# Second stage of a decoder layer: two normalisations on ScalarE, output biases on TensorE, FP4 rounding constant in one bit operation, h quantised as one row of 704

## The chip, the cores and the metric

One Trainium2 chip, all 8 cores. Each core runs the same program on its own eighth of the batch, and nothing is exchanged between cores. The metric is the device time of the slowest core, in microseconds (us). Engines are named as in the profile: PE (TensorE), PEld (its weight loads), DVE (VectorE), ACT (ScalarE), POOL (GpSimd), SP (SyncE, here the DMA queue). Each engine runs its own list of instructions in order and waits on semaphores.

## The reference, cut to what matters

```python
x = _layernorm(x + self_attention(x))        # 16 heads of 16, output product @ Wo.T + bo
x = _layernorm(x + cross_attention(x, ctx))  # output product @ Wout.T + bout, no bias on q, k, v
x = _layernorm(x + ffn(x))

def fp4_quant_dequant(x):                    # blocks of 16 along the last dimension
    scale = max(max|x| / 6, 1e-12)
    q = GRID[searchsorted(MID, |x / scale|)] * sign(x) * scale   # GRID 0, .5, 1, 1.5, 2, 3, 4, 6
def ffn(x):                                  # weights are quantised too
    xq = quant(x)
    h = silu(xq @ gate.T) * (xq @ up.T)      # 704 columns
    return quant(h) @ down.T
```

x is 128 x 128 x 256; _layernorm subtracts the mean and divides by sqrt(variance + 1e-5), with no weights.

## The kernel before

Each core takes 16 tiles of 128 tokens by 256 columns. A first stage does the self attention of all tiles and writes it to DRAM; it also quantises the FFN's weights on the way. The second stage, which the change is about, is a software pipeline of 20 steps. In step r five tiles are at work: o = r (output product of the self attention, residual, first normalisation, x1), sc = r - 1 (queries and scores of the cross attention), cx = r - 2 (its context, output product, residual, second normalisation, x2, and the quantisation of x2 to xq), ga = r - 3 (gate and up products, silu, quantisation of h) and dn = r - 4 (down product, residual, third normalisation, output). All five are at work in steps 4 to 15; step 16 has no o, 17 no sc, 18 no cx, 19 only dn. The order of the work on each engine is written out by hand: one loop over r for each engine, and semaphores between them count tiles. An engine that waits in one place holds back all that stands behind it.

Parts that matter here:

- PE, step r: turn of x1 (L346), first half of the attention product (L334), turn of the attention rows, second half, projection of q (L280), turn of xq (tile ga, waits for xq_split), turn of the context ct (tile cx, L340; it signals tok_b), by_token for wo_o (L288), gate_up(0) (L294, 12 products of 352 columns: gate and up of h's first half), turn of ctx, gate_up(1), by_token for wo_n (L288), first scores of pair 0, turns of the quantised h, first scores of pair 1, down product (L463), products and shifts of the scores.
- ACT, step r: copies xt_b, xq_high, ct_b, cn_o (copy_normalised, L701), xt_c (xqt, L724), the queries q, the high part of h's first half, tanh of gate 0, cn_n, tanh of gate 1, the high part of h's second half, hqt, mt, v, then the normalisation of x1 (L757: r_o times rstd_o plus shift_o), its high part, and the exponentials.
- DVE, step r: context times inverted denominators (L955), y_sb for the tile of the step before (output, L1096: normed, L1034), low part of the queries (L920), r_o (L1022) and its statistics (L1026 over columns, L1030 for mean and variance), silu products of both halves of h (L1087, L1093), r_n, maxima of the scores of pair 0 (L943), statistics of r_n, maxima of pair 1, x2 (normed, L1034), and then the quantisation of x2, interleaved with that of h's first half: block maxima (L1043), nudge (L1048), reciprocal (L1053), scales (L1056), division (L1061), exponents (L1065), constants (L1070), addition (L1074), take-off (L1205), and the product that gives xq (L1210). Behind xq come the addition for h's first half, all of h's second half, and between them r_f = down product + x2 with its statistics (output_sum, half_stats, stats), and last the denominators of the next tile (L949, which waits for tok_b).
- POOL, step r: the low parts of the quantised h (L844), rsqrt_var (L813 variance + eps, L814 power -0.5) for o with the two steps of shift_o (L855, L856), rsqrt_var for n, the low part of x1 (L865), xb_n = x1 + bout (L867), xb_o = x + bo of the next tile (L819), the low part of xq (L874), dequantise(0) (take-off L835, product L837), rsqrt_var for f, dequantise(1).
- SP, step r: x and the attention rows of tile r + 2, then the output of tile dn.

Rounding to the FP4 grid is done by adding and taking off a large constant whose exponent follows that of the value: exponents masks the exponent bits, constants forms max(that, 1) times ROUND_HALF.

Of the kernel before, what the change touches and what calls it, by code (L numbers as in the profile page):

```python
# [14 lines left out]
P = 128  # L15
# [21 lines left out]
EXPONENT = 0x7F800000  # L37
ROUND_HALF = 1.5 * 2.0 ** 22
XT_LOAD = 4
# [13 lines left out]
for _name, _width in (("ident", P), ("parity", 2), ("gates", 4), ("bq_bk", 2 * D), ("bv", D), ("bias", 2 * P),  # L53
# [11 lines left out]
    "x_in0 x_in1 att_in0 att_in1 cn_ps_o cn_o wo_o xb_o stat_o rstd_o shift_o x1 x1_high x1_split xt_ps_b xt_b "  # L65

    "mem_in0 mem_in1 mem_in2 mem_in3 mem_high mem_split kv_ps kv_high k_low q_ps_b q_b q_low_b v_b max_ps_b0 max_ps_b1 max_b0 max_b1 mt_ps_b mt_b "
    "score_b0 score_b1 exp_b0 exp_b1 pv_b ct_b tok_b ctxn_b cn_ps_n cn_n wo_n xb_n stat_n rstd_n "

    "x2_norm xq_c xq_high xq_split xt_ps_c xt_c gate0 up0 gate1 up1 tanh0 tanh1 h0 h1 rnd0 rnd1 hf0 hf1 hh0 hh1 hq0 hq1 "  # L70
    "ht_ps0 ht_ps1 ht0 ht1 down_c stat_f rstd_f y y_out0 y_out1 "
# [4 lines left out]
def build(nc, xt, x, ctxt, w_self, w_cross, w_ffn, small, out):  # L76
# [3 lines left out]
    with es:  # L80
# [31 lines left out]
        bias_kq = sb("bias_kq", [P, P])  # L112
        neg_half = sb("neg_half", [P, 1])
# [33 lines left out]
        xb_o = sb("xb_o", [P, D])  # L147
        x1 = sb("x1", [P, D])
        x1_16 = sb("x1_16", [P, 2, D], F16)
        xb_n = sb("xb_n", [P, 3, D])  # L150
# [19 lines left out]
        hs = sb("hs", [P, 2, 3, HALF // BLK])  # L170
# [49 lines left out]
        def _(sp):  # L220
# [35 lines left out]
            for r in range(STEPS):  # L256
                nxt = r + 2
                if nxt < TILES:
                    sp.wait_ge(s["xb_o"], r + 1)
# [11 lines left out]
        def _(pe):  # L271
# [14 lines left out]
            def by_token(to, lhs, w):  # L286
                for c in range(KC):
                    ins = pe.matmul(to[:, 0:D], lhs[:, c, :], w[:, c, :], start=(c == 0), stop=(c == KC - 1))  # L288
                return ins
# [157 lines left out]
            pe.wait_ge(s["wt_split"], PIECES)  # L447
            keys_values("attention")
            for r in range(STEPS):
# [51 lines left out]
                if o is not None:  # L501
# [3 lines left out]
                    by_token(bank[1], no.cn, wself[:, 3, :, :]).then_inc(s["wo_o"], 1)  # L505
# [11 lines left out]
                if cx is not None:  # L517
                    pe.wait_ge(s["cn_n"], cx + 1)
                    by_token(bank[2], nb.cn, wcross[:, 3, :, :]).then_inc(s["wo_n"], 1)
# [41 lines left out]
        def _(act):  # L561
# [121 lines left out]
            for r in range(STEPS):  # L683
# [13 lines left out]

                def copy_normalised(t, n, src, tile):
# [43 lines left out]
                if dn is not None:  # L742
                    for part in range(2):
# [3 lines left out]
                           .then_inc(s["ht" + str(part)], 1)  # L747
                if sc is not None:
# [4 lines left out]
                if o is not None:  # L753
                    at_least(act, "x1_split", o)
                    at_least(act, "xb_n", o)
                    act.wait_ge(s["shift_o"], o + 1)
                    act.activation(x1[:, :], no.r[:, :], ACT.Identity, bias=no.shift[:, 0:1], scale=no.rstd[:, 0:1])\  # L757
                       .then_inc(s["x1"], 1)
                    act.wait_ge(s["x1"], o + 1)
                    at_least(act, "xt_ps_b", o)  # L760
                    act.activation(x1_16[:, 0, :], x1[:, :], ACT.Copy).then_inc(s["x1_high"], 1)
                    if o == 0:
                        copy_keys_values("first x1")
                if sc is not None:
                    exponentials(a, "b", 0, sc)
                    exponentials(a, "b", 1, sc)

        @block.gpsimd
        def _(pool):
# [41 lines left out]
            def rsqrt_var(t, n, tile):  # L811
                pool.wait_ge(s["stat_" + n], tile + 1)
                link(pool.tensor_tensor(t.var[:, :], t.mv[:, 1:2], eps[:, :], ALU.add))  # L813
                pool.tensor_tensor(t.rstd[:, :], t.var[:, :], neg_half[:, :], ALU.pow).then_inc(s["rstd_" + n], 1)  # L814

            def add_bias(tile):
                pool.wait_ge(s["x_in" + str(tile % 2)], 16 * (tile // 2 + 1))
                at_least(pool, "stat_o", tile)
                pool.tensor_tensor(xb_o[:, :], x_o[:, tile % 2, :], bo_row, ALU.add).then_inc(s["xb_o"], 1)  # L819
# [7 lines left out]
            low_of_mem(0, 2)  # L827
            add_bias(0)
            low_of_mem(2, 11)
            for r in range(STEPS):  # L830
                o, sc, cx, ga, dn = (tile_of(r, stage) for stage in range(5))

                def dequantise(half, tile):
                    pool.wait_ge(s["rnd" + str(half)], tile + 1)
                    link(pool.tensor_tensor(tg[:, half, :], tg[:, half, :], hm[:, half, :], ALU.subtract))  # L835
                    at_least(pool, "hh" + str(half), tile)
                    pool.tensor_tensor(blocks(hq[:, half, :]), blocks(tg[:, half, :]), spread(hs[:, half, 0, :]),  # L837
# [12 lines left out]
                if o is not None:  # L850
                    rsqrt_var(no, "o", o)

                    pool.wait_ge(s["rstd_o"], o + 1)
                    at_least(pool, "x1", o)
                    link(pool.tensor_tensor(no.shift[:, :], no.mv[:, 0:1], no.rstd[:, :], ALU.mult))  # L855
                    pool.tensor_tensor(no.shift[:, :], no.shift[:, :], neg_one[:, 0:1], ALU.mult)\  # L856
                        .then_inc(s["shift_o"], 1)
                    if o == 0:
                        low_of_mem(11, 12)
                if cx is not None:  # L860
                    rsqrt_var(nb, "n", cx)
                if o is not None:
                    pool.wait_ge(s["x1_high"], o + 1)
                    at_least(pool, "xt_ps_b", o)
                    pool.tensor_tensor(x1_16[:, 1, :], x1[:, :], x1_16[:, 0, :], ALU.subtract).then_inc(s["x1_split"], 1)  # L865
                    at_least(pool, "stat_n", o - 2)
                    pool.tensor_tensor(xb_n[:, o % 3, :], x1[:, :], bout_row, ALU.add).then_inc(s["xb_n"], 1)  # L867
                    if o + 1 < TILES:
                        add_bias(o + 1)
# [7 lines left out]
                if dn is not None:  # L877
                    rsqrt_var(nf, "f", dn)
# [453 lines left out]
```

## Time and profile before

| | us |
|---|---|
| three runs of the kernel before | 528.22, 529.25, 538.66 |
| median | 529.25 |
| profiled execution, span of the slowest core (core 3) | 528.2 |
| spans of the other cores in it | 518.9 to 526.3 |
| busy on core 3: PE, PEld, DVE, ACT, POOL | 432.5, 326.3, 419.5, 311.9, 215.2 |

The profiled execution's time is that of its slowest core, 528.2 us. Busy times are unions over the span; a matmul's end is modelled, so a busy PE is not PE at its peak. Of the 40 slices of the span (13.2 us each), DVE is busy two to four tenths from 145 to 211 us, around the change from the first stage to the second, and nine tenths or more from 238 us to the last two slices.

### The profile page before, as it was taken

The page shows a single profiled execution, that of the slowest core. Times are in us where ns is not written, and L with a number is a line of the kernel's source. Part 1 is how long each engine was busy: PE and PEld are TensorE (multiplying, and loading weights), DVE is VectorE, ACT ScalarE, POOL GpSimd, SP SyncE. Part 2 cuts the span into 40 slices and gives each one's busy share as a digit, 9 for nine tenths or more (in the row PEclk, how much of TensorE's full clock was granted, in tenths as well). Part 3 has the DMA queues.
Part 4 walks back from the last instruction along what each step waited for, and adds up shares of the span by engine and source line. Part 5 has one row for each costly group of instructions (what it writes and reads, how often), then busy time and mean ns, then how long its engine had stood idle before and what let it go on. Part 6 is the DMA issues. An engine that isn't in the chain of part 4 may idle for free.

```text
span 528.2 us, 17749 instructions; the slowest of 8 cores (518.9 to 528.2 us)
## 1 busy us (share of the span) xinstructions
PE 432.5 (82%) x6052; PEld 326.3 (62%) x6052; DVE 419.5 (79%) x1025; ACT 311.9 (59%) x579; POOL 215.2 (41%) x351
## 2 busy tenths in 40 slices
PE   2788888888878978888888879879889887987875
PEld 2667667676757866665666556566566565655543
DVE  3778778888644234689999999999999999999793
ACT  2597898889968655445554644555555465454231
POOL 2231231312111343325546645645655664563341
PEclk9798999999989979799999999999999999988989
DMA  7920111100351210000001001101101100000000
GB/s 207 306 82 11 13 23 13 23 12 13 45 148 12 52 31 22 22 2 22 3 31 33 12 21 33 32 2 31 32 2 32 32 12 3 12 12 1 12 11 22
DMA packets 42328, 19.04 MB, mean 36 GB/s; under 512 B 34048, under 2 KB 40192, under 8 KB 42112
## 3 DMA queue, kind: packets, MB, share of 16 engines
q1 hardware_dynamic: 42240, 17.90, 13.6%
q8 instruction: 51, 0.84, 0.7%
q14 instruction: 37, 0.30, 0.2%
HBM read 13.70 MB, written 4.19 MB: 34 GB/s over the span
## 4 chain that ended last, share of the span: by engine, by line
issue 26%; DVE 24%; PE 20%; ACT 17%; POOL 8%; DMA 2%; DVEq 1%; ACTq 1%; POOLq 0%; SPq 0%
ACT scores L599 5%; DVE mx L943 5%; ACT e L574 5%; PE work L280 4%; PE scores L294 4%; PE work L340 2%; DMA small_sb<-small 2%; POOL hq L837 2%; DVE q L920 2%; POOL tg L835 2%; POOL xq L874 2%; ACT q L564 2%; PE work L294 2%; DVE hh L1087 1%; POOL rstd_f L814 1%
## 5 line engine op out<-in xcount | busy, mean ns | idle before, releaser
L943 DVE TENSOR_REDUCE mx<-scores 128x8 f32<-128x1024 f32 x64 | 77.3, 1211 | 19.5 <-PE scores L307 19.5
L574 ACT ACTIVATE e<-scores 128x1024 f32<-128x1024 f32 x64 | 64.8, 1021 | 5.0 <-PE scores L324 5.0
L294 PE MATMUL scores<-wgu,xqt 128*128 128x352 f16 x384 | 65.2, 322 | 1.6 <-ACT xqt L724 1.6
L294 PEld LDWEIGHTS scores<-wgu,xqt 128*128 128x128 f16 x384 | 38.3, 100 | 22.6 <-issue 2.5
L746 ACT ACTIVATE hqt<-work 128x768 f16<-128x768 f16 x32 | 24.2, 808 | 32.3 <-PE work L346 32.3
L463 PE MATMUL work<-wdn,hqt 128*128 128x256 f16 x288 | 36.8, 276 | 7.8 <-ACT hqt L746 7.8
L805 POOL TENSOR_TENSOR wnorm<-wnorm,wmagic 128x384 f32<-128x384 f32 x12 | 12.0, 998 | 74.6 <-DVE wnorm L1012 74.6
L324 PE MATMUL scores<-mt,negsel 128*128 128x128 bf16 x512 | 40.7, 224 | 1.7 <-ACT mt L581 1.7
L334 PE MATMUL work<-e,v 128*32 128x128 f32 x1024 | 39.6, 281 | 1.6 <-ACT e L574 0.7
L581 ACT ACTIVATE mt<-work 128x128 bf16<-128x128 f32 x32 | 8.9, 277 | 51.6 <-PE work L340 51.6
L324 PEld LDWEIGHTS scores<-mt,negsel 128*128 128x128 bf16 x512 | 29.9, 99 | 9.6 <-issue 4.7
L463 PEld LDWEIGHTS work<-wdn,hqt 128*128 128x128 f16 x288 | 26.9, 99 | 13.3 <-issue 10.3
L599 ACT ACTIVATE scores<-bias_qk 128x1024 f32<-128x1024 f32 x32 | 32.8, 1024 | 3.3 <-DVE bias_kq L975 1.8
L599 ACT ACTIVATE scores<-bias_kq 128x1024 f32<-128x1024 f32 x32 | 32.8, 1024 | 1.9 <-DVE mx L943 1.9
L920 DVE SCALAR_TENSOR_TENSOR q<-work,qk_scale,q 128x256 f16<-128x256 f32 x64 | 27.8, 475 | 5.2 <-ACT q L564 2.6
L334 PEld LDWEIGHTS work<-e,v 128*32 128x32 f32 x1024 | 25.9, 111 | 9.7 <-issue 7.6
L280 PE MATMUL work<-xt_a,wself 128*128 128x128 f16 x384 | 30.8, 236 | 0.0
L317 PE MATMUL scores<-q,k 32*128 32x128 f16 x768 | 28.4, 220 | 2.9 <-issue 2.8
L835 POOL TENSOR_TENSOR tg<-tg,hm 128x352 f32<-128x352 f32 x30 | 27.9, 931 | 6.6 <-DVE tg L1074 6.6
L837 POOL TENSOR_TENSOR hq<-tg,hs 128x352 f32<-128x352 f32 x30 | 26.3, 875 | 6.0 <-DVE mv_f L1030 2.9
L874 POOL TENSOR_TENSOR xq<-xq 128x256 f16<-128x256 f32 x16 | 10.7, 669 | 44.0 <-ACT xq L711 44.0
L317 PE MATMUL scores<-q,xt_a 32*128 32x128 f16 x768 | 27.8, 218 | 1.0 <-DVE mx L943 1.0
(154 smaller groups left out, 1123.0 us busy)
## 6 DMA issues: line engine op xcount, KB each, us to landing
wraw<-w_ffn SPq DMA_DIRECT2D x3, 768.0 KB, 15.3
xt_a<-xt SPq DMA_DIRECT2D x4, 512.0 KB, 15.9
x_o<-x SPq DMA_DIRECT2D x16, 128.0 KB, 2.2
ctx_dram<-ctx SPq DMA_DIRECT2D x16, 128.0 KB, 3.0
wraw<-ctxt SPq DMA_DIRECT2D x4, 512.0 KB, 8.9
att<-ctx_dram SPq DMA_DIRECT2D x16, 128.0 KB, 2.2
out<-y_sb SPq DMA_DIRECT2D x16, 128.0 KB, 1.7
wself<-w_self SPq DMA_DIRECT2D x2, 512.0 KB, 8.6
```

The source lines that it names most:

```text
L280: ins = pe.matmul(to[:, cols], w[:, w_part, c // KC, kc, (c % KC) * P:(c % KC + 1) * P], src[:, x_part, kc, :], start=(not biased and kc = ...
L294: ins = pe.matmul(to[:, 0:width], lhs[:, x_part, c, :], w(w_part, c), start=(c == 0 and n == 0), stop=(c == KC - 1 and n == len(PARTS) - 1))
L317: pe.matmul(scores[:, g, idx * P:(idx + 1) * P], k[:, k_part, :], q[:, q_part, :], start=not seeded and idx == 0 and n == 0, stop=False, s ...
L324: ins = pe.matmul(scores[:, g, idx * P:(idx + 1) * P], negsel[:, g * PER_BANK + idx, :], t.mt[:, :], start=False, stop=True, skip_group_ch ...
L334: ins = pe.matmul(to[c0:c0 + ROWS, (h // 4) * P:(h // 4 + 1) * P], a.v[:, side, h, :], a.e[:, g, idx, :], start=True, stop=True)
L463: ins = pe.matmul(bank[0][:, 0:D], hqt16[:, h_part, c * P:(c + 1) * P], wdn[:, w_part, c, :], start=(n == 0 and c == 0), stop=(n == len(PA ...
L574: act.activation(t.e[:, 2 * pair:2 * pair + 2, :, :].rearrange("p g h n -> p (g h n)"), scores[:, 2 * pair:2 * pair + 2, :].rearrange("p g ...
L599: return act.activation(scores[:, 2 * pair:2 * pair + 2, :].rearrange("p g (h n) -> p (g h) n", n=P), table[:, :].unsqueeze(1).broadcast_t ...
L835: link(pool.tensor_tensor(tg[:, half, :], tg[:, half, :], hm[:, half, :], ALU.subtract))
L837: pool.tensor_tensor(blocks(hq[:, half, :]), blocks(tg[:, half, :]), spread(hs[:, half, 0, :]), ALU.mult).then_inc(s["hf" + str(half)], 1)
L920: ins = dve.scalar_tensor_tensor(flat(a.q[:, side, 1, m, :, :]), src[:, 0:KC * P], qk_scale[:, m:m + 1], flat(a.q[:, side, 0, m, :, :]), A ...
L943: dve.tensor_reduce(t.mx[:, 2 * pair:2 * pair + 2, 0:PER_BANK], scores[:, 2 * pair:2 * pair + 2, :].rearrange("p g (h k) -> p g h k", k=P) ...
```

## The change

1. The second and third normalisations (x2 and the output y) move from DVE (normed, removed) to ACT: normalise, an Identity activation with rstd as scale and shift as bias, as x1 had. POOL's rsqrt_var therefore makes shift for all three, in four linked operations. ACT's output(tile) of the step before stands behind ct_b and ahead of cn_o; the one for x2 behind the hqt copies and ahead of mt. At r = 19 the last y stands at the end.
2. bo and bout are added on PE: by_token_biased starts each output product with a product of ones and a row that holds the bias in two parts (high and low, out_bias, made by eight small DVE operations at the start). POOL's xb_o and xb_n are gone; r_o reads x_o and r_n reads x1, which has three buffers now.
3. The rounding constant is one bit operation (and with the exponent mask, or with RAISE). The limit from below is taken in by the addition and the take-off as max(magic, ROUND_LEAST), in scalar_tensor_tensor. Division scales carry 2^-8, and the scales a minus sign, since the take-off gives magic minus norm.
4. h is quantised as one row of 704 columns (one round_h) rather than two halves, and its take-off is on DVE; POOL's dequantise keeps only the product.
5. The order of DVE changes: the statistics of r_n come ahead of both maxima; all of h's quantisation alternates with x2's ahead of xq; behind xq come output_sum, denominators, half_stats, stats.

```diff
 # PE
+            def by_token_biased(to, lhs, w, bias):
+                pe.matmul(to[:, 0:D], ones[:, :], bias, start=True, stop=False)
                 for c in range(KC):
+                    ins = pe.matmul(to[:, 0:D], lhs[:, c, :], w[:, c, :], start=False, stop=(c == KC - 1))
 # ACT
+                def normalise(to, t):
+                    return act.activation(to, t.r[:, :], ACT.Identity, bias=t.shift[:, 0:1], scale=t.rstd[:, 0:1])
+                def output(tile):
+                    act.wait_ge(s["shift_f"], tile + 1)
+                    at_least(act, "y_out" + str(tile % 2), 16 * (tile // 2))
+                    normalise(y_sb[:, tile % 2, :], nf).then_inc(s["y"], 1)
 ...
                     act.activation(a.ct[:, :], bank[2], ACT.Copy).then_inc(s["ct_b"], 1)
+                if r > DOWN:
+                    output(r - 1 - DOWN)
                 if o is not None:
                     copy_normalised(no, "o", bank[1], o)
 ...
+                if cx is not None:
+                    act.wait_ge(s["shift_n"], cx + 1)
+                    at_least(act, "stat_f", cx - 2)
+                    normalise(x2[:, cx % 3, :], nb).then_inc(s["x2_norm"], 1)
                 if sc is not None:
                     copy_shift(a, "b", sc, bank[1])
 # POOL
+            def rsqrt_var(t, n, tile, reader):
                 pool.wait_ge(s["stat_" + n], tile + 1)
+                at_least(pool, reader, tile)
                 link(pool.tensor_tensor(t.var[:, :], t.mv[:, 1:2], eps[:, :], ALU.add))
+                link(pool.tensor_tensor(t.rstd[:, :], t.var[:, :], neg_half[:, :], ALU.pow))
+                link(pool.tensor_tensor(t.shift[:, :], t.mv[:, 0:1], t.rstd[:, :], ALU.mult))
+                pool.tensor_tensor(t.shift[:, :], t.shift[:, :], neg_one[:, 0:1], ALU.mult)\
+                    .then_inc(s["shift_" + n], 1)
                 def dequantise(half, tile):
-                    pool.wait_ge(s["rnd" + str(half)], tile + 1)
-                    link(pool.tensor_tensor(tg[:, half, :], tg[:, half, :], hm[:, half, :], ALU.subtract))
+                    pool.wait_ge(s["grid_h"], tile + 1)
 # DVE
+                def magnitudes(self):
+                    self.done = mark(dve.tensor_scalar(self.magic.bitcast(U32), self.norm.bitcast(U32), EXPONENT, RAISE,
+                                                       ALU.bitwise_and, ALU.bitwise_or))
                 def add(self):
+                    self.done = mark(dve.scalar_tensor_tensor(self.norm, self.magic, ROUND_LEAST, self.norm,
+                                                              ALU.max, ALU.add))
+                def take_off(self):
+                    return dve.scalar_tensor_tensor(self.norm, self.magic, ROUND_LEAST, self.norm,
+                                                    ALU.max, ALU.subtract)
 # DVE, behind the quantisation
                     dve.tensor_tensor(blocks(xq[:, :]), blocks(xn_c[:, :]), spread(xs_c[:, 0, :]), ALU.mult)\
                        .then_inc(s["xq_c"], 1)
+                if dn is not None:
+                    summed_f = output_sum()
+                if cx is not None and ga is not None and cx + 1 < TILES:
+                    inverted = denominators("b", bank[2], cx + 1)
+                if dn is not None:
+                    halves_f = half_stats(nf, summed_f)
 ...
+                    stats(nf, "f", halves_f)
```

The quantisation of a full step ahead of xq, in the new order of DVE: block maxima of h (704 columns), wait for x2_norm, maxima of x2, nudge h, nudge x2, reciprocal h, reciprocal x2, scales x2, scales h, division x2, division h, magnitudes x2, magnitudes h, addition x2, addition h, take-off x2, take-off h (signals grid_h), product xq.

## Rows read from the trace of the kernel before

**Rows 1.** The page, busy us (share of the span) xinstructions of each engine

```profile
PE 432.5 (82%) x6052; PEld 326.3 (62%) x6052; DVE 419.5 (79%) x1025; ACT 311.9 (59%) x579; POOL 215.2 (41%) x351
```

**Rows 2.** Stretches, all engines: length, busy (xinstructions), granted clock (PEclk), DMA share, GB/s

```profile
core 3: us, PE busy (x) PEld busy (x) DVE busy (x) ACT busy (x) POOL busy (x), PEclk, DMA share, GB/s
...
383.18:390.70 7.52, 6.95 (x128) 5.19 (x125) 7.24 (x21) 3.88 (x7) 2.96 (x5) 1.00 0.01 2
390.70:402.00 11.30, 9.06 (x81) 6.49 (x80) 10.97 (x30) 6.20 (x13) 7.93 (x13) 1.00 0.13 38
477.39:483.76 6.37, 5.68 (x104) 4.46 (x106) 6.09 (x21) 3.08 (x5) 0.74 (x2) 1.00 0.01 3
250.40:477.39 226.99, 191.15 (x2431) 138.78 (x2428) 218.00 (x562) 120.53 (x240) 128.37 (x211) 0.99 0.07 20
```

**Rows 3.** Waits of DVE, 246 to 479 us: total, times, longest us

```profile
DVE hh L1087 <- ACT th L689: 0.6, 1, 0.6
```

**Rows 4.** Timeline, a full step: start, length, engine, line, operation, tiles [idle before]

```profile
390.28 0.42 DVE L1210 TENSOR_TENSOR xq<-xn_c,xs_c 128x256 f32<-128x256 f32 x1
...
392.34 0.38 PE L346 MATMUL scores<-ident,xq 128*128 128x128 f16 x4 [1.56 <-POOL xq L874]
...
392.56 0.61 PE L340 MATMUL work<-small_sb,ct 128*128 128x128 f32 x4
...
393.00 1.03 PE L288 MATMUL work<-wself,cn_o 128*128 128x256 f32 x4
...
393.87 1.95 PE L294 MATMUL scores<-wgu,xqt 128*128 128x352 f16 x12
...
394.71 0.25 DVE L949 RECIPROCAL rden<-work 128x16 f32<-128x16 f32 x1
...
395.67 0.97 DVE L1034 TENSOR_SCALAR y_sb<-r_f,mv_f,rstd_f 128x256 f32<-128x256 f32 x1
...
396.15 1.95 PE L294 MATMUL scores<-wgu,xqt 128*128 128x352 f16 x12
...
397.94 1.03 PE L288 MATMUL work<-wcross,cn_n 128*128 128x256 f32 x4
...
402.00 1.19 DVE L943 TENSOR_REDUCE mx<-scores 128x8 f32<-128x1024 f32 x1
```

**Rows 5.** Timeline, the last output tile

```profile
523.37 0.42 DVE L1021 SCALAR_TENSOR_TENSOR r_f<-work,x 128x256 f32<-128x256 f32 x1 [2.51 <-PE work L463]
...
524.43 0.18 DVE L1030 BATCH_NORM_AGGREGATE mv_f<-st_f 128x2 f32<-128x6 f32 x1
...
524.75 0.19 POOL L813 TENSOR_TENSOR var_f<-mv_f,eps 128x1 f32<-128x1 f32 x1 [4.41 <-DVE mv_f L1030]
...
525.08 0.55 POOL L814 TENSOR_TENSOR rstd_f<-var_f,neg_half 128x1 f32<-128x1 f32 x1
```

**Rows 6.** Timeline, POOL's steps for shift_o, and ACT's normalisation of x1

```profile
381.13 0.55 POOL L814 TENSOR_TENSOR rstd_o<-var_o,neg_half 128x1 f32<-128x1 f32 x1
...
381.88 0.19 POOL L855 TENSOR_TENSOR shift_o<-mv_o,rstd_o 128x1 f32<-128x1 f32 x1 [0.20 <-POOL rstd_o L814]
...
382.21 0.19 POOL L856 TENSOR_TENSOR shift_o<-shift_o,neg_one 128x1 f32<-128x1 f32 x1
...
385.66 0.59 ACT L757 ACTIVATE x<-r_o,shift_o,rstd_o 128x256 f32<-128x256 f32 x1
```

**Rows 7.** Stretches, PE alone

```profile
483.00:485.80 2.80, 1.06 (x22) 1.00 0.00 0
485.80:489.30 3.50, 3.29 (x14) 0.51 0.00 0
...
216.40:223.00 6.60, 6.52 (x80) 0.50 0.08 24
```

**Rows 8.** Timeline at the start, the first tile's maxima and their turn

```profile
19.43 2.35 DVE L943 TENSOR_REDUCE mx<-scores 128x8 f32<-128x1024 f32 x2
...
23.44 0.42 PE L340 MATMUL work<-small_sb,mx 128*128 128x128 f32 x1
```

More of the change, by code:

```diff
@@ L63 @@
     "bias_a0 bias_a1 mt_ps_a mt_a score_a0 score_a1 exp_a0 exp_a1 pv_a ct_a tok_a ctxn_a ctx_out0 ctx_out1 "
-    "x_in0 x_in1 att_in0 att_in1 cn_ps_o cn_o wo_o xb_o stat_o rstd_o shift_o x1 x1_high x1_split xt_ps_b xt_b "
+    "x_in0 x_in1 att_in0 att_in1 cn_ps_o cn_o wo_o stat_o shift_o x1 x1_high x1_split xt_ps_b xt_b sums_done "
     "mem_in0 mem_in1 mem_in2 mem_in3 mem_high mem_split kv_ps kv_high k_low q_ps_b q_b q_low_b v_b max_ps_b0 max_ps_b1 max_b0 max_b1 mt_ps_b mt_b "
-    "score_b0 score_b1 exp_b0 exp_b1 pv_b ct_b tok_b ctxn_b cn_ps_n cn_n wo_n xb_n stat_n rstd_n "
-    "x2_norm xq_c xq_high xq_split xt_ps_c xt_c gate0 up0 gate1 up1 tanh0 tanh1 h0 h1 rnd0 rnd1 hf0 hf1 hh0 hh1 hq0 hq1 "
-    "ht_ps0 ht_ps1 ht0 ht1 down_c stat_f rstd_f y y_out0 y_out1 "
+    "score_b0 score_b1 exp_b0 exp_b1 pv_b ct_b tok_b ctxn_b cn_ps_n cn_n wo_n stat_n shift_n "
+    "x2_norm xq_c xq_high xq_split xt_ps_c xt_c gate0 up0 gate1 up1 tanh0 tanh1 h0 h1 grid_h hf0 hf1 hh0 hh1 hq0 hq1 "
+    "ht_ps0 ht_ps1 ht0 ht1 down_c stat_f shift_f y y_out0 y_out1 "
     "dve_step pool_step"
@@ L766, in _ @@
                     exponentials(a, "b", 1, sc)
+                if r == STEPS - 1:
+                    output(TILES - 1)
         @block.gpsimd
@@ L977, in _ @@
             low_heads_a(0)
+            for n, row in enumerate((bo_row, bout_row)):
+                link(dve.tensor_copy(out_bias[:, n, :], row))
+                link(dve.tensor_tensor(out_mid[:, n, :], row, out_bias[:, n, :], ALU.subtract))
+                link(dve.tensor_scalar(out_mid[:, n, :], out_mid[:, n, :], gates[:, 3:4], None, ALU.mult))
+                done = dve.scalar_tensor_tensor(out_bias[:, n, :], out_bias[:, n, :], gates[:, 2:3], out_mid[:, n, :],
+                                                ALU.mult, ALU.add)
+            done.then_inc(s["sums_done"], 1)
             for i in range(TILES + 1):
@@ L1094, in times_up @@
                        .then_inc(s["h" + str(half)], 1)
-                def output(tile):
-                    at_least(dve, "y_out" + str(tile % 2), 16 * (tile // 2))
-                    normed(y_sb[:, tile % 2, :], nf, "f", tile).then_inc(s["y"], 1)
                 if cx is not None:
@@ L1104, in _ @@
                     normalise_context(a, 0, "b", bank[2], inverted, "cn_ps_n", cx)
-                if tile_of(r - 1, DOWN) is not None and tile_of(r - 1, CONTEXT) is not None:
-                    output(tile_of(r - 1, DOWN))
                 if sc is not None:
@@ L1174, in _ @@
                         low_keys_of_mem(MEM_TILES["maxima " + str(sc)])
[L1176 to L1177 removed]
                 if o == 0:
                     low_keys_of_mem(range(10, 12))
+                if ga is not None:
+                    dve.wait_ge(s["h0"], ga + 1)
+                    dve.wait_ge(s["h1"], ga + 1)
+                    round_h.maxima(h_all)
                 if cx is not None:
[L1181 removed]
+                    dve.wait_ge(s["x2_norm"], cx + 1)
@@ new lines, in _ @@
+                if cx is not None:
+                    round_x.divide(x2[:, cx % 3, :])
+                if ga is not None:
+                    round_h.divide(h_all)
+                if cx is not None:
+                    round_x.magnitudes()
+                if ga is not None:
+                    round_h.magnitudes()
+                if cx is not None:
+                    round_x.add()
+                if ga is not None:
+                    round_h.add()
+                if cx is not None:
+                    rounded = mark(round_x.take_off())
@@ L1208, in _ @@
+                if ga is not None:
+                    round_h.take_off().then_inc(s["grid_h"], 1)
+                if cx is not None:
                     ready(rounded)
@@ new lines, in _ @@
+                if dn is not None:
[4 more added lines that the diff above has]
+                    halves_f = half_stats(nf, summed_f)
+                if ga is not None and cx is None:
+                    dve.wait_ge(s["grid_h"], ga + 1)
+                    scale_h(0, ga)
+                if dn is not None:
+                    stats(nf, "f", halves_f)
@@ L1267 @@
+                if ga is not None and cx is None:
+                    scale_h(1, ga)
+                    for half in range(2):
+                        low_of_h(half, ga)
 def kernel(x, ctx_1024, L0_attn_Wq, L0_attn_bq, L0_attn_Wk, L0_attn_bk, L0_attn_Wv, L0_attn_bv, L0_attn_Wo,
```

193 lines of the change are left out of this document (47 added, 146 removed).

## The prediction

> **What bounds the kernel now.** I read the page first: over the whole span PE is busy 82% and DVE 79%, which names no bound [rows 1]. The stretches do. From the second maxima of step r = 4 (250.40) to those of r = 16 (477.39) lie 12 equal steps in 226.99 us, 18.92 each, and there DVE is busy 218.00 of 226.99 [rows 2]. The waits of DVE in the stretch confirm it: the longest is one of 0.6 us, so DVE, which runs its list in order, is the bound of every full step [rows 3]. I then walked one step in the timeline and cut it in two. The first part, 383.18 to 390.70, goes from the start of the second maxima to the end of xq (L1210); the second, 390.70 to 402.00, goes back through ACT, POOL and PE to the same maxima one step on: 7.52 and 11.30, together 18.82 [rows 2]. PE waits for xq (1.56 us) and then runs to the output product wo_n without a long gap [rows 4]. So the parts form a loop: DVE's list up to xq, then PE's list from xq's turn over gate_up to wo_n, then DVE again. A lighter DVE list helps only as far as PE's half allows, and whatever ACT puts ahead of PE's half is paid in each step.
>
> **The first half, max to xq.** Where POOL hardly runs, in 477.39 to 483.76, the same list takes 6.37 (POOL busy 0.74 in it, against 2.96 in the half of 7.52) [rows 2]. From 6.37: away go the normalisation of x2 with its gap (0.41 + 0.1, and 0.1 of waiting for it), the constants of x (about 0.2, and 0.2 of exposed latency that the alternation with h hides) and the constants of h's half (0.26), 1.3 in all. h now stands whole ahead of xq. A column costs about (1.19 - 0.42)/768 = 1.0 ns, from the maxima over 1024 columns and a 256-column sum [rows 4, 5], so 352 more columns cost 0.35 in each of maxima and division, half of that in the bit operation, which I take at two columns a cycle (bounds 0.18 and 0.35), and 0.2 in the small operations: 1.1. Addition and take-off of 704 columns, formerly behind xq or on POOL, cost 0.8 each: 1.6. Sum 6.37 - 1.3 + 1.1 + 1.6 = 7.8. Of POOL's three operations there (x1's low part, xb_n, xb_o) one is left; the three cost 7.52 - 6.37 = 1.15, so one costs 0.4 (bounds 0 and 1.15). The new half is 8.2, 0.7 longer (bounds 7.8 and 8.9). The normalisation itself is hidden: its statistics now start 1.2 ahead of the second maxima, POOL's four steps end 1.9 after that (below) and ACT's 0.59 with a hand-over at 1.45 [rows 6], while maxima and h's maxima occupy DVE until 1.9. If that cover is gone, each 0.1 of lateness is 0.1 a step.
>
> The row y_sb shows what work of POOL at the same time can cost: 0.97, where a sum over as many columns takes 0.42 [rows 4, 5]. The Trainium skill's "GPSIMD Engine Reference" (Specifications) says that GpSimd shares its SBUF interfaces with VectorE and that contention arises for VectorE instructions in a 2-port mode or with two SBUF inputs. It speaks against h's addition and take-off, both of two SBUF inputs; by it the half would be 8.2, without it 7.8.
>
> **The second half, xq to max: a new wait.** Times from the end of xq (390.70). ACT and POOL split xq, PE turns it at 1.64 and turns the context at 1.86 to 2.47 [rows 4]. In the kernel before, the statistics of the output sum (L1026, L1030) are taken ahead of the denominators (L949, at 394.71), and nothing but DVE's own y_sb needs them. In the new order denominators(cx + 1) stands between output_sum and half_stats. It waits for tok_b, the turn of the next tile's context, which PE does in the next step behind the turn of xq. So mv_f comes only after PE has started the next step. And ACT's new output(r - 1 - DOWN) stands in that step ahead of cn_o, xqt and q, so everything that feeds PE is queued behind it. Step by step, with 0.15 for a hand-over between engines (statistics end at 524.61, var_f starts at 524.75 [rows 5]): turn of the context ends 2.47; denominators 2.62; half_stats 0.2 later, 2.82; statistics 0.53 later, 3.35 (two such steps lie between 523.37 and 524.43); POOL var 3.67 (+0.32), power 4.00 (+0.33), product with the mean 4.75 (381.13 to 381.88, +0.75), sign 5.08 (+0.33), done 5.27 [rows 5, 6]; ACT starts y at 5.42, which takes 0.59 as x1's normalisation does [rows 6]; cn_o, 256 columns, 5.95 to 6.32; PE starts wo_o at 6.47, where it started at 2.30 [rows 4]. That is 4.17 later, in each step, with PE idle for 4.0 of it.
>
> From there: wo_o 0.87 and its bias product 0.12 (twelve of 352 columns take 1.95, so 256 columns about 0.12); gate_up(0) and the turn of ctx 2.01 rather than 2.28, since ctx is long there; gate_up(1) 1.79; wo_n 0.12 + 1.03 + 0.15 [rows 4]. DVE starts r_n at 12.56, and sum, half and whole statistics and the first maxima (0.53 + 0.53 + 0.1 + 1.13) bring the second maxima to 14.85, against 11.30: 3.55 longer. DVE itself has gained: y_sb, xb waits, take-offs on POOL. That gain vanishes in waits, first for tok_b (about 2.2 us), then for tanh1 and wo_n. One step is 8.2 + 14.85 = 23.05 instead of 18.82: 4.2 more, and for 12 steps 51.
>
> **The clock.** PE is granted full speed through the full steps [rows 2]. Near the end it was busy only 1.06 of 2.80 us, and the next 3.5 us, with gate_up(0) in them, ran at 0.51, the 1.2 GHz level [rows 7]. Earlier 6.6 us of dense work ran at 0.50 [rows 7]. In the new step PE is busy 0.8 of some 6.5 us (idle from about xq's end to 1.64, and again from 2.47 to 6.47), which is less than in that row. I expect half speed in wo_o and part of gate_up: half of 3.3 us, 1.6 a step, bounds 0 and 3.3 (half of 6.6). For 12 steps 19.
>
> The Trainium skill's "TensorE: Matmul & The Clock Gate" (HAM oscillation) warns of this: a loop that makes the array wait in each pass falls back to the low clock and starts each pass cold. By it the total is 610; with the clock kept at 1.00 it is 591.
>
> **The ends.** Start: eight small linked operations on DVE ahead of the first maxima. At 0.52 each they are bounded by 0 and 4.2; the maxima end at 21.78 and PE turns them only at 23.44, so 1.7 is covered and DVE's later list loses some: 1.6 [rows 8]. POOL loses xb work in the first steps: -0.5 (bounds -2 and 0). Step 16 to 17 has no wo_o, but xqt is behind y just so: first half 7.8 instead of 6.37, second half 4.1 more, the low clock being there already: +5.5. Step 17 to 18: without maxima to cover it, and with h ahead, xq is 1.7 later; y waits for POOL behind the first dequantise, 2.4 more. The last step: y goes over four POOL steps and ACT, 0.8 more than before. +4.9 (bounds 1 and 8).
>
> **Sum.** 528.2 + 51 + 19 + 1.6 - 0.5 + 5.5 + 4.9 = 610 (609.7). The profiled execution's span is 528.2, the median of the runs 529.25, 0.2% apart, so I take no correction.
>
> **The rivals.** (a) The wait is there and the clock stays up: 591. For it: in the steps of before, PE waits 1.56 us each and stays at 1.00. Against: four idle microseconds more. 0.15. (b) The clock stays low for 6.6 us a step: 610 + 12 * 1.7 = 630. For it the long row [rows 7], against it the shorter one. 0.08. (c) No new wait counts: y's shift is there when ACT reaches output. It needs statistics taken before PE's turn of the context. Then the second half is 11.30 less y_sb and waits, but not under PE's own chain, 10.6; with 8.2 a step is 18.8, as now, and with the ends some 533: within 2%. Against it stands the order in the diff. 0.08. (d) The DVE list was all that mattered and PE's load becomes the bound: PE's 191.15 us over 12 steps are 15.9 each [rows 2], with two bias products 16.2. 12 * (18.92 - 16.2) = 33 less, some 503. It decides from the point where the loop's two halves sum to under 18.9. Against it: PE's waits come from a chain, not from load. 0.04. The forecast gets 0.65.
>
> **Range.** 588 to 632: it takes in (a) and (b), and holds a spread of 0.8 in the period's first half; it leaves out (c) and (d). A measurement tells about 2% from no change. Faster by over 2%: 0.04. Within 2%: 0.08. Slower by over 2%: 0.88.
>
> **What would show it.** Right: steps of 23 to 25 us between second maxima; DVE idle in each step for PE's turn of the context (rden) and for tanh; half_stats of r_f behind rden; ACT's y waiting for POOL's shift_f, some 3 us; PE idle 4 us ahead of wo_o; PEclk 0.5 in a part of each step; DVE busy down to about two thirds. Wrong: y on ACT without a wait, or a step under 20 us. If the step is 23.0 with the clock at 1.00, only the clock term falls. If xq ends later than 8.9 after the second maxima, the first half was mis-sized, or x2_norm was not covered.

## The result, and the profile after

The changed kernel takes 618.69 us (median of 4 runs, 617.85 to 619.42), the kernel before 528.74 (median of 4): a ratio of 1.172, 95% interval 1.169 to 1.174. The ratio leaves out one slow run of the kernel before, 538.66 us, as the ratios below leave out such runs, in which some cores are granted a lower clock. The forecast was 610, range 588 to 632. The profiled execution's span is 617.9.

The page, busy us (share of the span) xinstructions, as [rows 1]:

```profile
PE 460.1 (74%) x6084; PEld 340.6 (55%) x6084; DVE 378.9 (61%) x855; ACT 328.8 (53%) x611; POOL 173.7 (28%) x353
```

DVE has 170 instructions and 41 us of work less, and the kernel is 90 us longer. The 12 full steps, and the two halves of one, as [rows 2]:

```profile
core 2: us, PE busy (x) PEld busy (x) DVE busy (x) ACT busy (x) POOL busy (x), PEclk, DMA share, GB/s
254.31:553.03 298.72, 214.86 (x2455) 152.27 (x2453) 185.17 (x430) 133.51 (x264) 96.01 (x213) 0.86 0.05 15
404.81:412.92 8.11, 7.31 (x131) 5.47 (x128) 8.10 (x20) 4.65 (x9) 1.31 (x4) 1.00 0.01 2
412.92:429.70 16.78, 10.73 (x78) 7.34 (x79) 7.43 (x20) 6.58 (x14) 6.79 (x15) 0.80 0.08 24
```

A step takes 298.72 / 12 = 24.89 us, against 18.92. DVE was busy 218.00 of 226.99 us and is busy 185.17 of 298.72. The first half (second maxima to the end of xq) is still full of DVE's work; in the second it is busy 7.43 of 16.78. The waits of DVE, ACT and PE from 280 to 500 us (total, times, longest), as [rows 3], say for what:

```profile
DVE q L929 <- ACT q L570: 33.8, 9, 3.8
DVE hh L1105 <- ACT th L695: 22.9, 17, 1.8
DVE rden L958 <- PE work L345: 20.7, 9, 2.8
```

```profile
ACT y_sb L705 <- POOL shift_f L838: 38.8, 9, 4.9
```

```profile
PE work L291 <- ACT cn_o L715: 34.7, 9, 3.9
PE scores L351 <- POOL xq L883: 15.7, 9, 1.8
```

They are one chain, seen from three engines: once a step ACT stands 4.25 us at y, and PE 3.86 at the output product behind it. The timeline of one step (start, length, [idle before]), as [rows 4]:

```profile
403.64 2.35 DVE L952 TENSOR_REDUCE mx<-scores 128x8 f32<-128x1024 f32 x2
...
412.51 0.41 DVE L1214 TENSOR_TENSOR xq<-xn_c,xs_c 128x256 f32<-128x256 f32 x1
...
414.55 0.38 PE L351 MATMUL scores<-ident,xq 128*128 128x128 f16 x4 [1.76 <-POOL xq L883]
414.77 0.61 PE L345 MATMUL work<-small_sb,ct 128*128 128x128 f32 x4
415.49 0.26 DVE L958 RECIPROCAL rden<-work 128x16 f32<-128x16 f32 x1 [2.23 <-PE work L345]
...
416.13 0.18 DVE L1047 BATCH_NORM_AGGREGATE mv_f<-st_f 128x2 f32<-128x6 f32 x1
...
416.52 0.19 POOL L835 TENSOR_TENSOR var_f<-mv_f,eps 128x1 f32<-128x1 f32 x1 [1.48 <-DVE mv_f L1047]
...
417.88 0.19 POOL L838 TENSOR_TENSOR shift_f<-shift_f,neg_one 128x1 f32<-128x1 f32 x1
...
418.22 0.60 ACT L705 ACTIVATE y_sb<-r_f,shift_f,rstd_f 128x256 f32<-128x256 f32 x1 [4.25 <-POOL shift_f L838]
418.73 0.36 ACT L715 ACTIVATE cn_o<-work 128x256 f32<-128x256 f32 x1
...
419.24 0.37 PE L291 MATMUL work<-out_bias,ones 128*128 128x256 f16 x1 [3.86 <-ACT cn_o L715]
419.40 1.92 PE L293 MATMUL work<-wself,cn_o 128*128 128x256 f32 x4
...
421.11 2.99 PE L299 MATMUL scores<-wgu,xqt 128*128 128x352 f16 x12
...
424.15 1.95 PE L299 MATMUL scores<-wgu,xqt 128*128 128x352 f16 x12
```

The reader is to follow it downwards: xq ends at 412.92; PE turns xq and then the next tile's context; only then can DVE invert the denominators; behind that, late, come mv_f, POOL's four steps, y and cn_o; PE starts the output product 6.32 after xq, where it had started at 2.30 [rows 4]. The same twelve products of gate_up take 2.99 and then 1.95: the first ran at half clock. PE alone, from the dense work of the step before to that of this step, as [rows 7]:

```profile
393.50:399.20 5.70, 5.70 (x19) 0.50 0.08 26
399.20:416.20 17.00, 13.13 (x188) 1.00 0.06 17
416.20:418.99 2.79, 0.00 (x0) 0.53 0.00 0
418.99:423.30 4.31, 4.06 (x13) 0.51 0.09 30
423.30:428.00 4.70, 4.59 (x42) 1.00 0.06 15
```

The granted clock falls while PE stands at cn_o, and comes back only 4.1 to 5.7 us into the dense work behind it.

### The profile page after: what moved, and what is told of

It is laid out like the page before. It is cut to its first block, busy times and chain, and to the rows that moved or that the text cites. A ratio compares the mean times of both kernels' runs of the same rounds, so it can differ in the third digit from the quotient of the medians.

```text
span 617.9 us, 17584 instructions; the slowest of 8 cores (611.4 to 617.9 us)
## 1 busy us (share of the span) xinstructions
PE 460.1 (74%) x6084; PEld 340.6 (55%) x6084; DVE 378.9 (61%) x855; ACT 328.8 (53%) x611; POOL 173.7 (28%) x353
## 4 chain that ended last, share of the span: by engine, by line
PE 36%; issue 24%; DVE 16%; ACT 14%; POOL 5%; DMA 2%; ACTq 1%; DVEq 1%; POOLq 0%; SPq 0%
PE scores L299 12%; PE work L293 6%; DVE mx L952 5%; ACT scores L605 4%; ACT e L580 4%; PE work L345 3%; PE work L283 3%; PE scores L312 2%; PE work L351 2%; DMA small_sb<-small 2%; POOL xq L883 2%; POOL rstd_f L836 1%; ACT q L570 1%; PE scores L322 1%; PE work L299 1%
## 5 line engine op out<-in xcount | busy, mean ns | idle before, releaser
L299 PE MATMUL scores<-wgu,xqt 128*128 128x352 f16 x384 | 80.1, 371 | 11.1 <-ACT xqt L740 11.1
L299 PEld LDWEIGHTS scores<-wgu,xqt 128*128 128x128 f16 x384 | 44.5, 117 | 43.8 <-issue 15.3
L580 ACT ACTIVATE e<-scores 128x1024 f32<-128x1024 f32 x64 | 64.9, 1021 | 5.4 <-PE scores L329 5.2
L862 POOL TENSOR_TENSOR hq<-hq 128x352 f16<-128x352 f32 x30 | 25.6, 852 | 97.7 <-ACT hq L701 97.7
L705 ACT ACTIVATE y_sb<-r_f,shift_f,rstd_f 128x256 f32<-128x256 f32 x16 | 9.6, 600 | 70.9 <-POOL shift_f L838 70.9
L1105 DVE SCALAR_TENSOR_TENSOR hh<-th,scores 128x352 f32<-128x352 f32 x32 | 16.7, 521 | 48.8 <-ACT th L695 48.8
L291 PE MATMUL work<-out_bias,ones 128*128 128x256 f16 x32 | 9.8, 306 | 42.9 <-ACT cn_o L715 42.2
L958 DVE RECIPROCAL rden<-work 128x16 f32<-128x16 f32 x32 | 8.2, 255 | 54.5 <-PE work L345 54.5
L695 ACT ACTIVATE th<-scores 128x352 f32<-128x352 f32 x32 | 14.9, 465 | 44.5 <-PE scores L299 44.5
L605 ACT ACTIVATE scores<-bias_kq 128x1024 f32<-128x1024 f32 x32 | 32.8, 1024 | 6.2 <-DVE mx L952 6.2
L605 ACT ACTIVATE scores<-bias_qk 128x1024 f32<-128x1024 f32 x32 | 32.8, 1024 | 3.1 <-DVE bias_kq L984 1.7
```

The costliest lines, as they stand in the source:

```text
L299: ins = pe.matmul(to[:, 0:width], lhs[:, x_part, c, :], w(w_part, c), start=(c == 0 and n == 0), stop=(c == KC - 1 and n == len(PARTS) - 1))
L580: act.activation(t.e[:, 2 * pair:2 * pair + 2, :, :].rearrange("p g h n -> p (g h n)"), scores[:, 2 * pair:2 * pair + 2, :].rearrange("p g ...
L605: return act.activation(scores[:, 2 * pair:2 * pair + 2, :].rearrange("p g (h n) -> p (g h) n", n=P), table[:, :].unsqueeze(1).broadcast_t ...
L862: pool.tensor_tensor(hq16[:, 1, to], hq[:, half, :], hq16[:, 0, to], ALU.subtract)\
```

## The experiments

A step below is the time between the starts of the pairs of maxima of r = 4 and r = 16, over 12, in the profiled execution.

**1. Denominators behind the statistics of r_f, on DVE alone.** Theory: the statistics wait for PE's turn of the next tile's context, and y and PE's output product wait for them. Rival: the order of those few DVE operations does not matter, and y's place on ACT is all.

```diff
                 if dn is not None:
                     summed_f = output_sum()
-                if cx is not None and ga is not None and cx + 1 < TILES:
-                    inverted = denominators("b", bank[2], cx + 1)
                 if dn is not None:
                     halves_f = half_stats(nf, summed_f)
...
                     stats(nf, "f", halves_f)
+                if cx is not None and ga is not None and cx + 1 < TILES:
+                    inverted = denominators("b", bank[2], cx + 1)
```

> Only DVE's order is changed: the denominators stand behind the statistics of the output sum, as in the kernel before. Theory (y on ACT waits for statistics that wait for the next step's turn of the context): DVE has the statistics about 1 us after xq, but POOL does xq's low part and the first dequantise ahead of them (until 2.3 us after xq), so y can start at 4.1 instead of 5.3 us after xq: the wait shrinks by 1.2 us a step and does not vanish. Steps of 23.6 instead of 24.9 us, some 603 us in all; 580 if the clock stays up with it. Rival (the longer quantisation ahead of xq is what costs): no change, 617 to 620 us.

Measured: 603.36 us (ratio 1.141, 1.134 to 1.148), a step of 23.77, 1.1 less. In its timeline the statistics start right behind xq, yet ACT still waits:

```profile
502.12 0.18 DVE L1047 BATCH_NORM_AGGREGATE mv_f<-st_f 128x2 f32<-128x6 f32 x1
503.23 0.19 POOL L835 TENSOR_TENSOR var_f<-mv_f,eps 128x1 f32<-128x1 f32 x1
503.72 0.26 DVE L958 RECIPROCAL rden<-work 128x16 f32<-128x16 f32 x1 [1.41 <-PE work L345]
...
504.93 0.60 ACT L705 ACTIVATE y_sb<-r_f,shift_f,rstd_f 128x256 f32<-128x256 f32 x1 [2.72 <-POOL shift_f L838]
```

So the new wait for tok_b is real and costs about a fifth of the loss. What is left of the wait is POOL's four steps, with a product of h ahead of var_f; y's place puts them on PE's path, which the next experiment tests.

**2. ACT's output y behind the high part of h's second half, and nothing else.** The rival here is the heavier list ahead of xq.

```diff
-                if r > DOWN:
-                    output(r - 1 - DOWN)
                 if o is not None:
                     copy_normalised(no, "o", bank[1], o)
...
                     high_of_h(1, dn)
+                if r > DOWN:
+                    output(r - 1 - DOWN)
```

> Only ACT's order is changed: y of the step before stands behind the high part of h's second half instead of ahead of cn_o. Theory: the wait leaves PE's path, the clock stays at 1.00, the half from xq to the second maxima falls to PE's own chain of 10.6 us, the other half stays at 8.1: steps of 18.8 us, 538 us in all (530 to 546), level with the kernel before. Rival (longer quantisation is what costs): over 600 us. Rival (DVE's lighter list alone decides once the wait is gone): steps of 16.5 us, some 508 us.

Measured: 540.66 us (1.022, 1.013 to 1.032). The 12 steps:

```profile
250.99:482.18 231.19, 193.55 (x2455) 143.52 (x2453) 183.03 (x430) 133.56 (x264) 95.58 (x213) 0.98 0.07 19
```

19.27 a step (nine of the twelve took 18.9 to 19.1), and the clock back at 0.98. Moving one instruction of 0.6 us takes away 5.6 of the 6.0 us that a step had gained, the clock's part included. DVE still waits for the denominators (2.8 at most), but PE waits neither for cn_o nor for anything of DVE's behind them. The last tile also shows it, as the statistics of the last two tiles lie 7.26 us apart here, and 9.47 in the changed kernel.

**3. Both.**

> Both edits. Theory: with y out of PE's way the place of the denominators costs nothing, so this is within 0.5% of the run with y late alone, 538 us. Rival (the order of denominators and statistics has a price of its own): over 1% apart.

Measured: 537.91 us (1.017, 1.012 to 1.023), a step of 19.13: half a per cent from the one with y alone. Once y is late, the order of DVE's few operations is worth almost nothing; the two cures are not additive, since they cure one wait.

**4. The clock by itself.** Fourteen products of 512 columns, into a bank that nobody reads at that time, fill PE's wait; they only add work.

```diff
+                    if r > DOWN:
+                        for _ in range(14):
+                            pe.matmul(scores[:, 1, 0:512], ident16[:, :], wgu[:, 0, 0, 0:4 * P], start=True, stop=True)
                     pe.wait_ge(s["cn_o"], o + 1)
```

> Kernel after plus 14 products of 512 columns in each step ahead of PE's wait for cn_o, into a bank of scores that is free there; their results are overwritten. Theory (PE's idle stretch lowers the clock, which costs the products behind it 1.8 us a step): the clock stays at 1.00, the wait stays at its length, steps of 23.1 us, 595 to 600 us in all. Rival (the clock falls for another reason, or its fall is hidden): 617 us or more, by as much as the added products come into the way.

Measured: 596.92 us (1.129, 1.123 to 1.135). The 12 steps, and the output product and gate_up in one:

```profile
253.41:531.16 277.75, 227.90 (x2609) 156.97 (x2607) 183.86 (x431) 133.54 (x264) 95.69 (x213) 0.98 0.05 16
```

```profile
407.25 0.27 PE L291 MATMUL work<-out_bias,ones 128*128 128x256 f16 x1 [0.83 <-ACT cn_o L718]
407.35 1.03 PE L293 MATMUL work<-wself,cn_o 128*128 128x256 f32 x4
408.22 1.95 PE L299 MATMUL scores<-wgu,xqt 128*128 128x352 f16 x12
```

The step is 23.15: PE is busy 13.0 us more over the 12 steps, and the clock is 0.98 instead of 0.86. The wait kept its length, as the output product starts 6.31 us after xq, and without the added work 6.32. It is back at 1.03 (1.92), and gate_up(0) at 1.95 (2.99). The last of the 12 steps has no output product, so nothing was added to it, and it took 25.00 (25.09 in the changed kernel); the eleven others average 22.98 instead of 24.88, 1.90 less each. That is the clock term, measured: 21 of the 90 us.

**5. The list ahead of xq.** On top of both orders (experiment 3), h's addition and take-off move behind xq; then its division and magnitudes too.

```diff
-                    round_h.divide(h_all)      # ahead of xq
-                    round_h.magnitudes()
-                    round_h.add()
-                    round_h.take_off().then_inc(s["grid_h"], 1)
 # behind xq, ahead of output_sum:
+                    round_h.divide(h_all)      # second run only
+                    round_h.magnitudes()       # second run only
+                    round_h.add()
+                    round_h.take_off().then_inc(s["grid_h"], 1)
```

> y late and statistics first, and h's addition and take-off (704 columns each) moved behind xq, where DVE waits 2.2 us for PE's turn of the context. Theory (the two halves of the step are a serial loop): the half ahead of xq loses 1.6 us, the other half keeps its length because the two operations fill a wait: steps of 17.2 instead of 18.8 us, 538 - 12 * 1.65 = 518 us. Rival (the load of DVE decides, wherever an operation stands): no change, 536 to 540.

Measured: 517.94 us (0.980, 0.974 to 0.986), a step of 17.78. The total is the expected one, the step is not: 1.35 less than in experiment 3, where some 1.6 was expected. That makes 16 of the 20 us; the others came outside the 12 steps, so the total is right in part by luck.

> The run before, with h's division and magnitudes behind xq too. Theory: 1.3 us less ahead of xq; 3.0 us of h now stand behind it against a wait of 2.2 us and 0.9 us before tanh, still covered: steps of 16.1 us, 504 us. Rival (PE's load of 16.2 us or DVE's list behind xq becomes the bound): steps of 16.7 us or more, 511 us or more.

Measured: 515.15 us (0.975, 0.972 to 0.978), a step of 17.58. That missed: 0.2 us a step came where some 1.1 was expected, and the rival held. In the run before, DVE's waits behind xq had shrunk to 0.9 us a step (7.9 for tanh and 1.7 for wo_n in the eleven steps from 260 to 450 us), so there was little wait left for h's operations to fill.

**6. The bias setup later.** The eight small operations that make out_bias move from ahead of the first maxima into the middle of the first stage, on top of the last.

> The run before, with the eight small bias operations done in the first stage behind the last weight piece instead of ahead of the first tile's maxima. Theory: the start loses the 1.6 us that I put on them, and a late place in the first stage costs under 0.5 us: 1.2 us less than the run before. Bounds 0 and 3.4 less. Rival (they were hidden): same time.

Measured: 513.82 us (0.973, 0.969 to 0.976), 1.3 less than the run beside it. Small as it is, the two sets of runs do not overlap. Its 12 steps, and what PE and DVE wait for between 260 and 450 us:

```profile
247.18:458.18 211.00, 190.83 (x2455) 139.62 (x2453) 191.63 (x430) 133.63 (x264) 93.94 (x213) 1.00 0.08 21
```

```profile
PE work L345 <- DVE ctx L964: 5.3, 9, 0.6
PE work L469 <- ACT hqt L762: 4.9, 11, 0.7
...
PE scores L351 <- POOL xq L883: 0.4, 1, 0.4
...
DVE xq L1207 <- DVE xn_c L1091: 1.9, 11, 0.2
DVE ctx L964 <- DVE rden L958: 1.7, 10, 0.2
```

PE is busy 190.83 of 211.00 us, its waits are short ones of 0.4 to 0.7, and the wait for xq (1.56 in every step before, [rows 4]) is gone. But DVE, busy 191.63 of 211.00, waits for no other engine at all; its two waits are for its own operation just before, and PE waits 0.6 for its ctx in most steps. By the reading that named DVE the bound of the kernel before [rows 3], DVE's list is the bound again, now with gaps between operations that depend on one another. So this is not rival (d): PE's load, 15.9 us of the 17.58, is close behind, but it is not what the step waits for. No run shortened DVE's list further to test this; experiment 8, which gives PE its input earlier and gains nothing, fits it.

**7. The same move alone.** h's addition and take-off behind xq, in the changed kernel with its own orders.

> Kernel after with nothing changed but h's addition and take-off behind xq: y stays ahead of cn_o and waits as before. Serial loop: the wait runs from xq, so it moves with it and each step loses the full 1.6 us: 618.5 - 13 * 1.6 = 598 us. Rival (the step is set by the wait alone, the half ahead of xq is hidden in it): 617 to 620 us.

Measured: 601.24 us (1.138, 1.132 to 1.144), a step of 23.76: 1.13 less, not 1.6. Two rows of its first half show why:

```profile
425.16 0.43 DVE L1090 SCALAR_TENSOR_TENSOR xn_c<-xm_c,xn_c 128x256 f32<-128x256 f32 x1
425.76 0.43 DVE L1210 TENSOR_TENSOR xq<-xn_c,xs_c 128x256 f32<-128x256 f32 x1 [0.17 <-DVE xn_c L1090]
```

With h between them, x's addition is followed 0.33 us later by h's; without it x's own next step follows at 0.52 (424.64 to 425.16), and xq at 0.60, since each waits for the one before. Two operations at 0.81 are gone, 0.19 + 0.27 came back: 1.16. The alternation was worth something.

**8. ACT normalises x1 ahead of x2**, its high part behind both, on top of 6; this gives PE x1 earlier.

> The run with the biases later, and on ACT the normalisation of x1 moved ahead of that of x2, its high part behind it, both ahead of mt. ACT waits 0.8 us for POOL's shift_n there, while shift_o is ready. Theory (with h behind xq, PE's own list from the turn of x1 to wo_n is the loop, and it starts when the exponentials of pair 0 end): the exponentials start 0.4 us earlier, steps of 17.2 instead of 17.6 us, 5 us less, 509 us. Rival (PE's chain does not wait for the exponentials but is full of work): same time, 513 to 515 us. Rival (x1 ahead makes x2_norm late and DVE waits for it): slower, by 0.5 us a step, 520 us.

Measured: 522.74 us (0.984, 0.979 to 0.990), which beats the kernel before but is 9 us worse than the run that it was to improve. Its window, and that of the same kernel on another chip (next run):

```profile
250.00:400.00 150.00, 146.28 (x1642) 106.92 (x1641) 128.59 (x289) 89.71 (x177) 63.01 (x145) 0.81 0.08 23
```

```profile
250.00:400.00 150.00, 137.48 (x1783) 100.77 (x1783) 136.46 (x308) 95.56 (x189) 64.45 (x147) 1.00 0.09 23
```

The granted clock stood at 0.81 for 150 us on six of the eight cores; in that time PE started 1642 products instead of 1783. Was that this kernel's denser PE, or the chip? Both kernels were run once more, together.

> The kernel of e7_bias_later once more, unchanged, on the same chip as the next run. The question is whether the granted clock of 0.81 that e9_x1_first showed through its full steps belongs to that kernel's density on PE or to the chip that it ran on. Theory (the kernel): this one keeps 0.98 or more between 250 and 400 us on nearly all cores, steps of 17.6 us, about 514 us. Rival (the chip or the moment): this one shows 0.81 on several cores too and comes out at 519 us or more.

> The kernel of e9_x1_first once more, unchanged. Theory (the density of PE's work takes the clock down): 0.81 again over the full steps, steps of 18.7 us there, 520 to 524 us, 1.5% above the run beside it. Rival (the chip or the moment): if the run beside it keeps its clock so does this one, with steps of 17.5 us and some 512 to 513 us, no more than 0.3% from the run beside it; or both fall alike.

Measured: 513.60 us (0.972, 0.970 to 0.975) and 513.17 us (0.972, 0.969 to 0.975), with the clock at 1.00 in both stretches. So the kernel does not bring 0.81 with it. The clocks of the cores say the same: in each of the six first runs two to six cores, always in pairs (0 and 1, 2 and 3, and so on), had a mean clock of 0.90 to 0.93 and set the time, and the other cores took 506 to 513 us, as on the second chip. The kernel before, run beside them on the first chip, had such pairs in 6 of its 11 runs. Between x1 ahead of x2 and x1 behind it, the last two kernels show no difference beyond their spread. These two are the best versions here: 2.8% faster than the kernel before, 17% than the changed one.

## Why the prediction was right, and where it was off

The sum against the two profiles:

| | predicted, us | measured, us |
|---|---|---|
| 12 full steps, all | +70 | 298.72 - 226.99 = +71.7 |
| of it the clock | +19 | 11 * (24.88 - 22.98) = +21 |
| up to the maxima of r = 4 | +1.1 | 254.31 - 249.19 = +5.1 |
| from the maxima of r = 16 to the end | +10.4 | 64.9 - 52.0 = +12.9 |
| total | +82 | +89.7 |

**First half:** predicted 8.2, measured 8.11. The normalisation of x2 was covered as said. The 0.4 for contention with POOL was the right size on the wrong instruction (below).

**Second half:** predicted 14.85 + 1.6, measured 24.89 - 8.11 = 16.8. Its marks after the end of xq were, predicted and measured: context's turn done 2.47 and 2.46, rden 2.62 and 2.57, start of mv_f 3.35 and 3.21, y 5.42 and 5.30, start of PE's output product 6.47 and 6.32. Experiment 2 shows that y's place is the cause, experiment 1 that the denominators ahead of the statistics are a part of it, about 1.1 a step, and experiment 3 that the two are one wait. Two details differ. ACT waits 4.25 for shift_f, not some 3; and DVE's gain went into a wait that the prediction did not name, 3.8 a step for the queries q, which stand behind y on ACT, and hardly into wo_n (1.0 us for r_n in 220).

**Clock:** predicted 1.6 a step, experiment 4 gives 1.9. Rival (a), clock stays up, is ruled out by the windows of PE, and rival (b), 6.6 us at half speed, by their 4.1 to 5.7. Rival (c), no new wait, would have been a step of 18.8; it is close to what experiment 2, with y late, does (19.27).

**Start, the first failed step of the prediction.** "POOL loses xb work in the first steps: -0.5" took the partly filled steps as otherwise unchanged. The setup cost less than said: the first maxima start at 23.39 instead of 19.43 [rows 8], but by the maxima of r = 1 only 1.0 us of it is left (199.90 against 198.93), and experiment 6 won 1.3 back. The steps r = 1 to 4 grew from 50.3 to 54.4. Step 3 has no y yet, and still it went from 18.1 to 20.9: h's 704 columns already stand ahead of xq, PE waits 2.6 for xq, not 1.8, and the clock falls (3.08 for gate_up, not 1.95):

```profile
244.63 0.38 PE L351 MATMUL scores<-ident,xq 128*128 128x128 f16 x4 [2.57 <-POOL xq L883]
...
246.84 3.08 PE L299 MATMUL scores<-wgu,xqt 128*128 128x352 f16 x12
```

Most of the growth is this clock, and it does not strike every core. In the same profile cores 0, 4 and 7 kept 1.00 from 200 to 254 us and took 49.6 us for these three steps, where six cores of the kernel before took 48.4 to 48.8; cores 1, 2 and 5 took over 54. The metric takes the slowest.

**End, the second.** From the maxima of r = 16 to the end of the last xq it was 24.6 (476.18 to 500.79) and is 32.8 (553.03 to 585.85): 8.2 longer, predicted 7.2 (1.4 + 4.1 + 1.7). Behind it, "y waits for POOL behind the first dequantise, 2.4 more" did not come (17.8 from there to the next statistics, 18.3 before), and from the last statistics to the end it is 4.8 against 3.8, 1.0 more and not 0.8. What came instead was missed: at r = 19 ACT's y of tile 14 stands ahead of the copies of the last h, so the last tile's whole remaining chain waits for POOL's shift:

```profile
603.67 0.17 DVE L1047 BATCH_NORM_AGGREGATE mv_f<-st_f 128x2 f32<-128x6 f32 x1
...
605.81 0.60 ACT L705 ACTIVATE y_sb<-r_f,shift_f,rstd_f 128x256 f32<-128x256 f32 x1 [6.19 <-POOL shift_f L838]
606.32 0.87 ACT L701 ACTIVATE hq<-hq 128x352 f16<-128x352 f32 x2
...
613.14 0.18 DVE L1047 BATCH_NORM_AGGREGATE mv_f<-st_f 128x2 f32<-128x6 f32 x1
```

The last two statistics lie 9.47 apart; before they lay 5.30 apart (519.13 to 524.43, the second in [rows 5]). Experiment 2 has 7.26, so 2.2 of the 4.2 are y's place. I take the other 2.0 to be h quantised as one row, whose second half can't start on its own; nothing tried that by itself. That the end as a whole was only 2.5 off is in part luck: 2.4 that did not come stood against 4.2 that was not foreseen.

**After the cure**, my working for the list ahead of xq was off twice: in experiment 5's second kernel I let the gain run on past the point where DVE has no wait left to fill, and in experiment 7 I counted durations without the latency that the alternation had hidden.

## What to carry to other kernels

An instruction moved to a less busy engine takes its inputs' lateness with it: everything queued behind it there now waits for the slowest of them. Here 0.6 us of work on a half-idle ACT cost 5.6 us in each step, and behind the copies that feed PE it cost next to nothing. So walk the chain that ends in the moved instruction, and put it behind all that feeds the engine with the dense work.

A new wait of some 4 us on PE has a second price, the clock, 1.9 us a step here; price the two apart. And work moved into an engine's wait is free only as long as some of that wait is left.

## What the runs showed of the hardware

**DVE and POOL.** The magnitudes of x, a bit operation on 256 columns, took 0.76 us in the full steps of the changed kernel and 0.28 in step 3, where POOL was idle by then. Timeline, with POOL's low part of x1 beside it:

```profile
408.85 0.88 POOL L877 TENSOR_TENSOR x<-x,x 128x256 f16<-128x256 f32 x1 [3.32 <-ACT x L779]
409.12 0.76 DVE L1080 TENSOR_SCALAR xm_c<-xn_c 128x256 uint32<-128x256 uint32 x1
```

DVE's operation ends at 409.88, 0.15 after POOL's at 409.73; in experiment 7 the same two end at 400.40 and 400.25, 0.15 apart again. I had laid the contention on h's addition and take-off; those took 0.88 us each while POOL was idle. In step 3 another instruction paid: there POOL started just ahead of h's division, which took 1.36 instead of 0.88, the same 0.48 more:

```profile
238.29 0.71 POOL L877 TENSOR_TENSOR x<-x,x 128x256 f16<-128x256 f32 x1 [2.84 <-ACT x L779]
238.39 1.36 DVE L1075 TENSOR_TENSOR tg<-hh,hs 128x704 f32<-128x704 f32 x1
```

So the price goes to whichever instruction of DVE comes second, and a change of order moves it. The Trainium skill's "SBUF — State Buffer" (Who interferes with whom) says that the second of the two engines to ask for the shared ports is blocked until the first has finished, rather than slowed. With the ends of the magnitudes and of POOL's operation 0.15 apart in both runs, and the division in step 3 ending 0.75 after POOL, most of its 0.88, the trace agrees.

**A third level of the granted clock.** In experiment 8's first profile six cores (0 to 5) were granted 0.81 over the whole stretch of 150 us, and cores 6 and 7 1.00. In its other five runs only one or two pairs of cores had a low mean clock, and the six times, 521.3 to 523.9 us, are still close together, because one such pair is enough to set the time. The same program on another chip had 1.00 there and took 513.17 us. The Trainium skill's "TensorE: Matmul & The Clock Gate" (Seeing it yourself) describes a current limiter that takes a whole die to 13/16, which is 0.8125, once three of its cores run dense products. The level agrees. Its reach does not: cores 4 and 5 were at 0.81 and cores 6 and 7 of the same die at 1.00, and in experiment 6 and in the last two kernels, with eight cores at the same dense work, the full steps shown ran at 1.00. Here the measurement decides, and what set it off stays open.
